# Gated cross-attention and mixture of experts on one core: zero rows in front of the regions, packed loads, a join by pairs of tokens, and matmuls of ones in three waits

## The edit

1. Each region gets 128 zero rows in front of its tokens, written when sequence 5 is loaded. The last tile of a region is moved back to end with the last token, so it may repeat rows of the tile before or read the zero rows; repeated and zero rows go to spill rows, by a table (row_is_new, spill_to) made in the plan. No send waits for zero rows any more.
2. Small vectors are packed on the host into two arrays, loaded by two DMAs, and weights and contexts have steps of their own in the order (L.*, N.ctx); FIRST, ORDER and LAST are rewritten.
3. The tile output is centred in the expert stage (256 times the row less its sum). The join takes 256 tokens a step, two per partition, over eight PSUM banks: ScalarE squares and sums (with an epsilon column), GpSimd takes the power, VectorE scales and adds. The row x1 has a DRAM array of its own.
4. 30, 24 and 64 matmuls of ones, not read, stand before the attention stage, before the expert stage and before the join.

```diff
 SENT, AT_GATE, AT_BACK = D + 2, D, D + 1
-KEPT, AT_X1 = TOP + 1, TOP
-SPILL = NB * T * KEPT
+SPILL = NB * T * TOP
 REGION = NB * T + P
 NT = NB * T * TOP // P + E - 1
...
-    "B.s1-1", "F.shift-1", "E.oN-1", "F.load+3", "E.out-2", "C.qk0-1", "C.qk1-1", "F.norm-1", "M.max3-1", "B.pv0-1",
-    "B.pv1-1", "B.s2-1", "E.norm-2", "M.mT-1", "A.v0", "E.gate-2", "M.max0", "A.xT+1", "A.v1", "X.max", "B.pv2-1",
+    "A.k0", "N.load+2", "N.ctx+2", "E.send-4", "M.max1-1", "F.aT-1", "A.k1", "M.max2-1", "E.copy-3", "E.aT-2",
+    "F.out-1", "B.s1-1", "F.shift-1", "E.oN-1", "F.load+3", "E.out-2", "C.qk0-1", "C.qk1-1", "F.norm-1", "M.max3-1",
...
 FIRST = """
-    S.set A.k0 A.k1 N.load N.load A.xT N.ln A.k0 A.q S.mask A.v0 N.ln A.xT M.max0 A.q M.max1 A.k1 M.max2 A.v1 M.max3
...
+    A.k0 N.ctx S.set S.mask A.k1 N.ln N.ln A.xT L.K A.k0 N.load A.q A.v0 A.xT N.load M.max0 L.Q A.q M.max1 A.k1 N.ctx
+    M.max2 L.V N.ln L.R A.v1 A.v0 L.B M.max3 A.v1 A.xT M.max0 M.mT A.k0 M.max1 W.gate0 B.s0 L.C0 A.v0 B.s1 L.C1 W.fold
+    M.max2 A.k1 M.max3 A.q B.s2 L.C2 M.mT L.C3 W.gate1 A.v1 B.s0 B.pv0 N.ln B.pv1 B.pv2 N.load N.load M.max0 A.xT A.k0
...
-JT = NB * T // P
+JW = 2
+JT = NB * T // (JW * P)
 JR = 4
-JOIN = Plan(JT, 8, JR, {"A": 0, "B": 1}, ["A.add", "B.norm"], {})
-X1_PARTS = 4
+JOIN = Plan(JT, 6, JR, {"A": 0, "S": 1}, ["A.add", "S.store"], {})
+X1_PARTS = 7
...
+                    elif step == "N.ctx":
+                        n, k = t.item("N"), t.slot("N")
                         if t.later("N", 2):
                             sp.wait_ge(made["A.k"], t.item("N", 2, -2))
                             sp.wait_ge(made["A.v"], t.item("N", 2, -2))
                         sp.dma_start(ctxT[:, k, :, :], io["ctxT"][bass.ds(n * P, P), :, :]).then_inc(ctx_loaded[k], DMA)
+                    elif s == "L":
+                        load_weights(step[2:])
...
-                    elif step == "E.rank" and t.item("E") == LAST_KNOWN:
-                        sp.wait_ge(rows_zeroed, 5)
-                        sp.wait_ge(rows_known, 1)
-                        for e in range(E):
-                            row_no = sp.value_load(next_i[0:1, e:e + 1], min_val=e * REGION, max_val=e * REGION + (LAST_KNOWN + 1) * T)
-                            sp.dma_start(io["sent"][bass.ds(row_no, BEHIND), :].rearrange("(p r) (h d) -> p (r h) d", r=4, h=2),
-                                         zero_row[0:BEHIND // 4, :].unsqueeze(1).to_broadcast([BEHIND // 4, 8, SENT // 2])
-                                         ).then_inc(tails_zeroed, DMA)
                     elif step == "F.shift":
                         n, k = t.item("F"), t.slot("F")
...
+            def load_weights(group):
+                if group == "K":
                     square(wxk, io["wxk"]).then_inc(w_loaded["K"], DMA)
-                    column(bxk, io["bxk"]).then_inc(w_loaded["K"], DMA)
...
-                if stage == "C":
-                    for w, a in ((wso, "wso"), (wsq, "wsq"), (wsk, "wsk"), (wsv, "wsv")):
-                        sp.dma_start(w[:, :, 0:D], io[a].rearrange("(c p) n -> p c n", p=P)).then_inc(w_loaded["C"], DMA)
-                    for b, a in ((bsq, "bsq"), (bsk, "bsk"), (bsv, "bsv"), (bso_column, "bso"), (ln1_g_column, "ln1_g"),
-                                 (ln1_b_column, "ln1_b")):
-                        column(b, io[a]).then_inc(w_loaded["C"], DMA)
-                    for b, a in ((bso, "bso"), (gate_b, "gate_b"), (ln1_g, "ln1_g"), (ln1_b, "ln1_b"),
-                                 (ln2_g, "ln2_g"), (ln2_b, "ln2_b")):
-                        row(b, io[a]).then_inc(w_loaded["C"], DMA)
+                elif group == "R":
+                    sp.dma_start(rows[:, :, :].rearrange("p i d -> p (i d)"), io["rows"].partition_broadcast(P)).then_inc(w_loaded["R"], DMA)
+                else:
+                    w, a = ((wso, "wso"), (wsq, "wsq"), (wsk, "wsk"), (wsv, "wsv"))[index_of(group)]
+                    sp.dma_start(w[:, :, 0:D], io[a].rearrange("(c p) n -> p c n", p=P)).then_inc(w_loaded["C"], DMA)
...
+                if n == 5:
+                    sp.wait_ge(rows_zeroed, 5)
+                    for e in range(E):
+                        sp.dma_start(io["sent"][e * REGION:e * REGION + P, :].rearrange("p (h d) -> p h d", h=2),
+                                     zero_row[:, :].unsqueeze(1).to_broadcast([P, 2, SENT // 2])).then_inc(margins_zeroed, DMA)
...
-            attention_over(sp)
+            sp.wait_ge(margins_zeroed, E * DMA)
...
+                    if t.base == 0:
+                        attention_over(sp)
...
-                        sp.wait_ge(join_added, t.item("A", 1, 1 - JR))
-                    sp.dma_start(join_in[:, k, :, :], kept[bass.ds(n * P, P), 0:TOP, :]).then_inc(join_loaded[k], DMA)
+                        sp.wait_ge(join_added, t.item("A", JW, JW - JW * JR))
+                    sp.dma_start(join_in[:, k, :, :, :].rearrange("p i r d -> p (i r d)"),
+                                 io["kept"][bass.ds(n * (JW * P * TOP), JW * P * TOP), :].rearrange("(p q) d -> p (q d)", q=JW * TOP)
+                                 ).then_inc(join_loaded[k], DMA)
...
-                        if t.item("E") > LAST_KNOWN:
-                            pool.wait_ge(tails_zeroed, E * DMA)
...
-                if t.active("B"):
-                    k = t.slot("B", JR)
-                    pool.wait_ge(join_steady, t.item("B", 1, 1))
-                    if t.later("B", JR):
-                        pool.wait_ge(result_steps, t.item("B", 2, 2 - 2 * JR))
-                    pool.tensor_tensor(join_inv[:, k, :], join_moments[:, k, 1:2], minus_half[:, :],
-                                       ALU.pow).then_inc(join_inverted, 1)
+                if t.active("A"):
+                    k = t.slot("A", JR)
+                    for i in range(JW):
+                        pool.wait_ge(join_squared, t.item("A", JW, i + 1))
+                        if t.later("A", JR):
+                            pool.wait_ge(join_scaled, t.item("A", JW, i + 1 - JW * JR))
+                        pool.tensor_tensor(join_inv[:, k, i:i + 1], square_mean[:, k, i:i + 1], minus_half[:, :],
+                                           ALU.pow).then_inc(join_inverted, 1)
...
-                if t.active("B"):
-                    n, k = t.item("B"), t.slot("B", JR)
-                    act.wait_ge(result_steps, t.item("B", 2, 2))
-                    act.dma_start(io["out"][bass.ds(n * P, P), :], result[:, k, :]).then_inc(result_stored[k], DMA)
+                if t.active("A"):
+                    k = t.slot("A", JR)
+                    for i in range(JW):
+                        act.wait_ge(join_added, t.item("A", JW, i + 1))
+                        if t.later("A", 1):
+                            act.wait_ge(join_squared, t.item("A", JW, i + 1 - JW))
+                        if t.later("A", JR):
+                            act.wait_ge(join_inverted, t.item("A", JW, i + 1 - JW * JR))
+                        act.activation(join_square[:, i, :], join_bank[k * JW + i][:, 0:D + 1], ACT.Square, scale=D ** -0.5,
+                                       accum_out=square_mean[:, k, i:i + 1]).then_inc(join_squared, 1)
+                if t.active("S"):
+                    n, k = t.item("S"), t.slot("S", JR)
+                    act.wait_ge(result_made, t.item("S", JW, JW))
+                    act.dma_start(io["out"][bass.ds(n * (JW * P), JW * P), :].rearrange("(p i) d -> p (i d)", i=JW),
+                                  result[:, k, :, :].rearrange("p i d -> p (i d)")).then_inc(result_stored[k], DMA)
             JOIN.run(act, join_turn)
             for k in range(JR):
-                act.wait_ge(result_stored[k], JT // JR * DMA)
+                act.wait_ge(result_stored[k], (JT + JR - 1 - k) // JR * DMA)
...
-            dve.tensor_tensor(tile_rest[:, :], tile_count[:, :], counts[:, 0:1], ALU.add).then_inc(plan_steps, 1)
+            dve.scalar_tensor_tensor(tile_rest[:, :], tile_count[:, :], float(-P), counts[:, 0:1], ALU.add, ALU.add).then_inc(plan_steps, 1)
             step(14)
+            dve.tensor_scalar(tile_want[:, :], tile_row[:, :], float(P), None, ALU.mult).then_inc(plan_steps, 1)
             dve.scalar_tensor_tensor(tile_row[:, :], tile_row[:, :], float(P), tile_rest[:, :], ALU.mult,
                                      ALU.min).then_inc(plan_steps, 1)
-            step(15)
+            step(16)
+            dve.tensor_tensor(tile_twice[:, :], tile_want[:, :], tile_row[:, :], ALU.subtract).then_inc(plan_steps, 1)
+            step(17)
             dve.scalar_tensor_tensor(tile_row[:, :], tile_expert[:, :], float(REGION), tile_row[:, :], ALU.mult,
                                      ALU.add).then_inc(plan_steps, 1)
+            step(18)
+            dve.tensor_scalar(tile_row[:, :], tile_row[:, :], float(P), None, ALU.add).then_inc(plan_steps, 1)
```

(178 more changed lines are left out.)

116 lines of the change are left out of this document (72 added, 44 removed), and 4 rows, old and new, of the table ORDER.

## What the kernel has to compute

```python
x = x + tanh(g_xattn) * xattn(layernorm(x), ctx, ctx)              # 16 heads, 112 queries x 375 keys
y = layernorm(x)
r = ln(y + attention(y), ln1_g, ln1_b)                             # 16 heads, 112 x 112
gates = softmax(r @ gW + gb); top2_scores, top2_idx = top_k(gates, 2)
h = relu(einsum('nd,edf->enf', r, W1) + b1)                        # 8 experts, 256 -> 512 -> 256
ff = einsum('ne,end->nd', w, einsum('enf,efd->end', h, W2) + b2)   # w: the two scores, else 0
x = x + tanh(g_ffn) * ln(r + ff, ln2_g, ln2_b)
```

## Baseline

| | |
|---|---|
| median of 3 executions | 1204.67 us (1204.16 to 1205.95) |
| profiled execution: time, span | 1206.33 us, 1204.6 us |
| busy share PE, DVE, ACT, POOL | 93%, 69%, 57%, 22% |
| last operation of the attention stage on VectorE ends | 877.5 us |
| plan: first operation, table ready | 877.4 us, 880.6 us |
| last send: issue begins, landed | 899.15 us, 901.7 us |
| first tile load issued, TensorE starts on it | 902.8 us, 905.0 us |
| last tile result landed, first join load issued | 1148.6 us, 1148.6 us |
| one expert tile on TensorE in the steady state | 0.22 + 1.79 + 1.73 us |
| one step of the join: PE (2 matmuls), POOL power | 0.87 us, 0.67 us |
| one step of the join on DVE: statistics, aggregate, epsilon, gain, result | 0.43, 0.17, 0.15, 0.47, 0.49 us |
| tensor_tensor of 128x256 on DVE | 0.42 us |
| one tile result in the expert stage on DVE: three steps of the row to go back to, sum, output | 0.21, 0.15, 0.15, 0.42, 0.49 us |

### Its profile

How to read it: one execution, slowest core, us unless ns; L and a number is a source line. 1 busy time by engine, 2 the same in 40 slices (tenths; PEclk the granted TensorE clock), 3 DMA queues, 4 the chain that set the end, 5 groups by cost and what they waited for, 6 DMA issues and landing times.

```text
span 1204.6 us, 36411 instructions
## 1 busy us (share of the span) xinstructions
PE 1114.6 (93%) x12924; PEld 836.5 (69%) x12925; DVE 828.1 (69%) x2431; ACT 687.4 (57%) x1186; POOL 268.7 (22%) x371
## 2 busy tenths in 40 slices
PE   7999999999999999999999999999609999999964
PEld 4676767777677677676677766666408999999842
DVE  6656577777777777777768687876714666666667
ACT  4667767777777777777676767665403333333200
POOL 1012112211222112222112221222311222222233
PEclk9999999999999999999999999998858999999988
DMA  6102412222111111111101110011146222222165
GB/s 151 34 29 62 121 57 76 69 84 70 41 38 38 33 51 34 41 41 42 34 20 50 49 34 26 29 33 56 40 101 193 72 70 70 70 70 70 52 214 161
DMA packets 66597, 79.18 MB, mean 66 GB/s; under 512 B 14008, under 2 KB 52536, under 8 KB 66328
## 3 DMA queue, kind: packets, MB, share of 16 engines
q1 hardware_dynamic: 52680, 54.24, 16.5%
q0 software_dynamic: 6096, 15.66, 3.9%
q10 hardware_dynamic: 7680, 7.34, 1.9%
HBM read 51.32 MB, written 25.90 MB: 64 GB/s over the span
## 4 chain that ended last, share of the span: by engine, by line
PE 87%; issue 5%; DVE 2%; DMA 2%; ACT 2%; another core or an unknown queue 1%; SPq 0%; POOL 0%; DVEq 0%; ACTq 0%; POOLq 0%
PE bank L1299 14%; PE quad L1309 11%; PE bank L1495 10%; PE quad L1507 9%; PE quad L1321 8%; PE sums L1332 7%; PE bank L1399 6%; PE bank L1446 4%; PE quad L1318 4%; PE bank L1292 3%; PE bank L1435 3%; PE bank L1467 2%; PE bank L1332 2%; PE bank L1416 1%; ACT probs L787 1%
## 5 line engine op out<-in xcount | busy, mean ns | idle before, releaser
L787 ACT ACTIVATE probs<-quad 125x1792 f32<-125x1792 f32 (+1 forms) x128 | 213.2, 1665 | 109.2 <-PE quad L1321 107.2
L1047 DVE TENSOR_REDUCE row_max_A<-quad 112x2 f32<-112x750 f32 x128 | 120.3, 940 | 89.6 <-PE quad L1309 86.1
L865 ACT ACTIVATE scored_half<-quad 112x750 bf16<-112x750 f32 (+1 forms) x160 | 131.7, 823 | 55.9 <-PE quad L1309 49.6
L1495 PE MATMUL bank<-tile_inT,tile_w 128*128 128x128 f32 x1008 | 124.7, 277 | 0.2 <-ACT tile_w L897 0.2
L1049 DVE TENSOR_REDUCE row_max_A<-scored_half 112x2 f32<-112x750 bf16 x128 | 118.9, 929 | 3.9 <-ACT scored_half L865 3.5
L1226 DVE TENSOR_SCALAR hiddenT<-bank,hidden_b 128x128 f32<-128x128 f32 x252 | 70.9, 344 | 73.2 <-PE bank L1495 73.2
L1495 PEld LDWEIGHTS bank<-tile_inT,tile_w 128*128 128x128 f32 x1008 | 119.2, 194 | 0.7 <-ACT tile_w L897 0.6
L1507 PE MATMUL quad<-output_w,hiddenT 128*128 x504 | 119.1, 380 | 0.0
L1309 PE MATMUL quad<-kT_A,qT_A 32*112 32x375 f32 x1024 | 116.1, 521 | 1.3 <-ACT probs L787 0.9
L1299 PE MATMUL bank<-ctxT,wxk 128*128 128x375 f32 x256 | 96.1, 500 | 7.8 <-DMA bxk<-in_bxk_dram 5.4
L749 POOL DMA_INDIRECT kept_dram<-tile_out,take_back x63 | 60.5, 961 | 186.5 <-DVE tile_out L1249 179.9
(11 more groups left out here) (225 smaller groups left out, 2058.5 us busy)
## 6 DMA issues: line engine op xcount, KB each, us to landing
ctxT<-in_ctxT_dram SPq DMA_DIRECT2D x32, 375.0 KB, 3.4
tile_in<-sent_dram SPq DMA_DIRECT2D x63, 129.0 KB
join_in<-kept_dram SPq DMA_DIRECT2D x28, 256.0 KB, 3.3
hidden_w<-in_hidden_w_dram SPq DMA_DIRECT2D x8, 512.0 KB, 4.2
output_w<-in_output_w_dram SPq DMA_DIRECT2D x8, 512.0 KB, 5.9
x_in<-in_x_dram SPq DMA_DIRECT2D x32, 112.0 KB, 2.4
x_res<-in_x_dram SPq DMA_DIRECT2D x32, 112.0 KB, 2.0
kept_dram<-x_shift SPq DMA_DIRECT2D x32, 112.0 KB, 3.4
```

The costliest lines, as they stand in the source:

```text
L787: act.activation(probs[0:rows, t.buffer("probs", step), :, :], quad[0:rows, :, 0:U * T], ACT.Exp, scale=SCALE).then_inc(taken[kind_of(step ...
L865: act.activation(scored_half[:, t.buffer("half", step), 0:RT // 2 * n].rearrange("t (r s) -> t r s", s=n), quad[0:T, RT // 2:RT, 0:n], ACT ...
L1047: dve.tensor_reduce(row_max["A"][:, i:P // 2:ROWS], quad[0:T, 0:RT // 2, 0:S], AX_X, ALU.max).then_inc(taken[kind], 1)
L1495: mm = pe.matmul(hidden_bank[k][:, f * P:(f + 1) * P], tile_w[:, k, c, f * P:(f + 1) * P], tile_inT[:, k, c, :], start=c == 0, stop=c == D ...
```

## Measured

The edit saved 3.2% of the run time.

The kernel after the change takes 1164.45 us (median of 8 executions, 1162.32 to 1166.84), beside 1201.99 us for the kernel before on the same chip: ratio 0.9679, 95% interval 0.9664 to 0.9694. The profiled execution took 1166.04 us, its span (first to last instruction) is 1163.4 us. The forecast was 1163 us, 42 us less than the 1204.67 us known then; measured are 37.5 us less than 1201.99 us.

A forecast was written before the change was run, and what follows sets the result against it. It took TensorE to bound most of the span, with gains only at the start, between the stages and in the join: 21 + 15 + 6 = 42 us off 1204.67 us, hence 1163 us, range 1154 to 1174.

The forecast's parts named there:

- The three terms of the sum: Forecast savings: 21 us between the stages, 15 us in the join, 6 us at the start, 42 us in all.
- Between the stages: Attention to expert stage: no zero-row wait 19.4 us, earlier value load 0.8, first tile's hidden matmuls up to 2; 21 us.
- 19.4 was forecast: Last two sends, freed of the zero-row wait, land near 882.3 us, not 901.7: 19.4 us.
- In the join: Join falls from 56 to 41 us, 15 us less: VectorE work 29 us in all, then DMA bounds it.
- 4 us to follow: Join: last step and store take 4 us after the 37 us of DMA.
- the scaling of 284 GB/s at a share of 0.94 to a ceiling of 300: Join: DMA limit of about 300 GB/s, so 7.3 MB read and 3.7 MB written take 37 us.
- 1.05 with gaps, as forecast: Join: VectorE's work per 128 tokens falls from about 1.7 to 0.9 us, or 1.05 with waits.
- At the start: Start of attention: warm-up matmuls and the order should save 6 us; the least trusted term.
- the strongest way to 1207 us: Expert stage rival: added VectorE centring and wait hold TensorE 0.7 us in each of 63 tiles, losing 44 us; held unlikely.

## Afterwards

### Why the prediction was right

The main cause of the 37.5 us (1201.99 to 1164.45 us) is that no zero rows are written at the end of the attention stage any more, in the way of the last sends. With such writes (2.9 MB, in pieces of 516 bytes) and the wait put back, the kernel took 1181.9 us, 18.4 us more. By the traces the join gave 15.5 us and the attention stage 5.8, and the expert stage took 1.7 back. The three terms of the sum (21, 15 and 6 us) came out as 21.5, 15.5 and 5.8 us, but only the first for the reason given, and of that one only a part was named. That the total fell within 2 us of the forecast also owes something to luck: the forecast started from 1204.67 us and took off 42, while the kernel before measured 1201.99 us over eight executions and 37.5 came off.

- Between the stages I forecast 21 us, by taking away the wait of the last sends for the zero rows; the traces show 21.5. From the last send row to the landing of the last send it was 24.3 us before and 4.6 after, 19.6 less where 19.4 was forecast. The mechanism was named only in part. With the writes put back and no wait for them the kernel took 1176.7 us, so about 13 us come from the traffic of these writes, which takes 0.84 of the DMA engines' time: VectorE waited 3.97 us for a buffer whose sends landed late, the last send took 8.42 us to land instead of 2.58, and the first tile load 3.33 instead of 2.04. The wait adds 5.4 us to that. The division need not hold for the kernel before: its writes were spread more thinly (121 GB/s at a share of 0.56), VectorE waited only 0.41 us for the same buffer, and its wait covered whatever else they delayed. The 1.06 MB of zero rows that the new kernel writes early show no cost: in the kernel with the old orders they run from 53.9 to about 60 us, and TensorE was busy 15.71 of the 16 us from 53 to 69 us, exactly as in the kernel before. Whether the gain would be as large with the 2.9 MB written early was not tried.
- In the join I forecast 15 us, and 15.5 came, but by luck: two errors cancelled. I let DMA bound it at 300 GB/s, for 37 us, with 4 us to follow. It moved 395 GB/s in the middle of the join in pieces of 4 KB and 2 KB, and 376 GB/s, with the join by single tokens, in pieces of 2 KB and 1 KB, so the 11 MB alone would need about 28 us (an estimate from the 395 GB/s); and from the end of TensorE's last sum (1155.6 us) it was another 7.8 us to the end. The step that failed is the scaling of 284 GB/s at a share of 0.94 to a ceiling of 300. Why DMA was slower before at that share stays open: the kernel after also has twice the bytes in flight and no saved rows between the results. What holds the second half of the join is the pass from ScalarE's square over the power, the gain and the result to the store, which ScalarE issues in the same queue before a later square: four tokens per partition pass in 4.2 to 4.7 us, of which VectorE's own work is about 3.6. With single tokens this pass serves two steps in 3.2 us and the kernel took 1174.6 us. With single tokens and the store three steps later instead of one it took 1161.6 us, and VectorE alone set the pace. So the lighter work of VectorE (0.50 and 0.44 us, 1.05 with gaps, as forecast, against 1.7 before) carries the gain by the traces, though no run put the old join back; working by pairs is one of two ways to keep ScalarE's store wait from spoiling it.
- At the start I forecast 6 us from warm-up matmuls and the order, and the attention stage gave 5.8, but neither of the two gave it. Without any matmuls of ones the kernel took 1160.2 us, no more than with them: the K matmuls, 2.2 us faster, are followed by a wait for the first normalized rows that is 2.1 us longer. With the old orders and the new loads it took 1163.7 us, the same as with the new orders. What is left is the packing, by elimination and by the traces, for no run put the small loads back. Before, 13 further loads, six of them of 1 KB in pieces of 4 bytes (2510 packets under 512 bytes from 10 to 28 us, against 114 with the old orders and packed loads), kept the DMA engines at a share of 1.03 for 97 GB/s just as the context of sequence 2 was issued. It landed after 6.1 us instead of 3.2, TensorE ran dry, and its granted clock went to 0.50 (1.2 GHz) from 28 to 32 us. So the forecast saw the loss rightly, a context behind small loads, and gave the gain to the wrong part of the change. The Trainium skill ("DMA: Bandwidth & Descriptors", Specifications) gives 512 bytes as the least transfer that runs at line rate. This trace agrees for pieces far below that, in that full engines moved 97 GB/s with such pieces among the traffic and 395 GB/s in the join without them; the zero rows in pieces of 516 bytes do not bear it out just above, with 174 GB/s at a share of 0.84. The 5.8 us are those of one trace: with the same attention stage and another join it ended 1.6 and 2.4 us earlier in two other traces.
- The expert stage cost 1.7 us that the sum lacked. Two parts of it show: the second tile's hidden matmuls took 2.40 us instead of 1.79 while the clock rose, and the last result needed 5.2 us instead of 4.6 from its last matmul to the first join load, with one more pass on VectorE (0.36 us) and a landing of 2.89 us instead of 2.40. The centring pass delayed no other tile: the period stayed 1.79 + 1.73 + 0.22 us, so the strongest way to 1207 us was not taken.

### What to carry to other kernels

When a wait on a DMA goes away, ask separately what its bytes cost those who never waited for it: here the traffic alone was 13 of the 18 us that came back with it, so lifting the wait and leaving the writes where they are would have left most of the cost. Try packing small loads before reordering them: here 13 small loads kept the DMA engines full, and the large load behind them took 6.1 us instead of 3.2. A busy share of DMA near 1 is no proof that its rate is at its limit. An engine that computes a step and issues the store of an earlier one should be given a few steps between the two, and a warm-up is worth only what the next wait does not take back.

### What the runs showed of the hardware

- Eight writes of 355 KB in pieces of 516 bytes took a share of 0.84 of the DMA engines for 174 GB/s, while loads and stores in pieces of 1 KB and more reached 376 to 395 GB/s at a share of 1.0.
- An indirect send of 112 rows landed in 2.6 us with little other traffic and in 8.4 us behind these writes.
- The granted clock falls in some short stretches that move from run to run of the same instructions. Windows of 10 to 20 us, first of the kernel after and then of the kernel with the zero rows and the wait put back, which is the same up to there:

```profile
10.00:20.00 10.00, 9.24 (x49) 6.52 (x50) 3.60 (x8) 5.12 (x13) 0.74 (x2) 0.83 0.52 171
```

```profile
10.00:20.00 10.00, 9.25 (x60) 6.04 (x60) 4.90 (x9) 6.64 (x15) 0.74 (x2) 1.00 0.52 168
```

Sequence 0 reached its ranks at 166.8 us in the first and at 165.1 in the second, so it lost 1.7 us there. Later it was the other way: in the kernel with the zero rows and no wait the clock fell to 0.50 from 570 to 575 us, where the kernel after kept 1.00, and sequence 16 reached its ranks at about 605 us in both. So differences of 2 to 3 us between two single traces are not an effect of a change.
